# Edge layer of a graph network: one-hots loaded from HBM instead of built, and three-term splits made by truncation in place

### What does this kernel compute?

```python
# layer 2, second half ("sage2" in the kernel)
h = relu(_sage_conv(x, src, dst, w1_l, b1, w1_r, n))
h = relu(_sage_conv(h, src, dst, w2_l, b2, w2_r, n))      # mean over the edges of h[src], two matmuls
x = layernorm(x + (h @ w_lin.T + b_lin))
# layer 3, the edge layer ("edge" in the kernel)
msg_input = concatenate([h[src], e], axis=-1)             # h is x here, e is edge_attr_64
hidden = relu(msg_input @ W1 + b1)
messages = hidden @ W2 + b2
agg = segment_sum(messages, dst, num_segments=n)
x = layernorm(x + relu(concatenate([h, agg], axis=-1) @ W3 + b3))
```

### Which lines change?

The sage2 pass stores each tile's `pick` (128 rows of 7168 bytes) to a tensor in HBM, from SyncE's queue, and VectorE waits for a store before it writes that buffer anew. The edge layer loads `pick` from there instead of building it, in SyncE's queue between two tiles' other loads. In the edge layer the sum of gathered rows and attributes is written in fp32 straight into the tile of terms, and rectified in place. The high term is its upper 16 bits, read by TensorE as bf16 with a stride of two elements; both of ScalarE's casts go. GpSimd subtracts the upper half to get the middle term (fp32, again used by its upper half), and the second difference is made in turn by GpSimd (batches 0 and 2 of a tile) and VectorE (1 and 3).

```diff
@@ cell_pass @@
+            def keep(n):
+                sp.wait_ge(pick_ready, n + 1)
+                sp.dma_start(k.picks[n * P:(n + 1) * P, :], pick[n % 2].rearrange("p n q -> p (n q)")
+                             ).then_inc(kept[n % 2], 16)
...
                     load(i, d)
+                    if keeping and i * PAIR + d > 1:
+                        keep(i * PAIR + d - 2)
...
+                if keeping:
+                    after(dve, kept[b], n // 2 * 16)
@@ edge_cells @@
+        def lowest(eng, n):
+            eng.wait_ge(rested, n + 1)
+            eng.tensor_tensor(term(n, 2), term(n, 1), upper(n, 1), ALU.subtract).then_inc(lowed[n % 2], 1)
...
         def _(sp):
             for d in range(NT):
                 after(sp, hot_ready, 2 * (d - 1))
                 sp.dma_start(rows16[d % 2], ...)
                 after(sp, added, (d - 1) * n_batch)
                 sp.dma_start(attr[d % 2], ...)
+                after(sp, segmented, (d - 1) * n_batch)
+                sp.dma_start(pick[d % 2].rearrange("p n q -> p (n q)"), k.picks[d * P:(d + 1) * P, :]
+                             ).then_inc(picked[d % 2], 16)
...
             for n in range(batches):
-                remainder(n)
-                if n > 0:
-                    lowest(n - 1)
-            lowest(batches - 1)
+                pool.wait_ge(rectified, n + 1)
+                pool.tensor_tensor(term(n, 1), term(n, 0), upper(n, 0), ALU.subtract).then_inc(rested, 1)
+                if n % 2:
+                    lowest(pool, n - 1)
...
-                after(dve, rested, n - 2)
+                after(dve, segmented, n - ring + 1)
...
             for d in range(NT):
+                m = d * n_batch
                 add(d, 0)
-                for half in range(2):
-                    if d + 1 < NT:
-                        hot_half(d + 1, half)
-                    add(d, 1 + half)
+                if d + 1 < NT:
+                    hot_half(d + 1, 0)
+                if d > 0:
+                    lowest(dve, m - 1)
+                add(d, 1)
+                if d + 1 < NT:
+                    hot_half(d + 1, 1)
+                add(d, 2)
+                lowest(dve, m + 1)
                 add(d, 3)
                 if d > 0:
                     finish(d - 1)
-                for half in range(2):
-                    if d + 1 < NT:
-                        pick_half(d + 1, half)
...
-                act.activation(part, part, ACT.Relu).then_inc(rectified, 1)
-                act.wait_ge(rectified, n + 1)
-                act.copy(term(n, 0), t3(part)).then_inc(high, 1)
+                act.activation(term(n, 0), term(n, 0), ACT.Relu).then_inc(rectified, 1)
-            def middles(n):
-                act.wait_ge(rested, n + 1)
-                act.copy(term(n, 1), t3(rest[n % 3][:, 0:width(n)])).then_inc(middle, 1)
...
                 for q in range(lo, hi):
-                    mm = pe.matmul(out, pick[d % 2][:, :, 1 + SPILLS + q], parts[n % ring][:, q - lo, :],
+                    mm = pe.matmul(out, pick[d % 2][:, :, 1 + SPILLS + q], uppers[n % ring][:, q - lo, :, 1],
                                    start=False, stop=False)
```

More of the change, by code:

```diff
@@ L153, in alloc @@
     k.starts = nc.dram_tensor("cell_starts", [BLOCKS, 1], I32).ap()
+    k.picks = nc.dram_tensor("cell_picks", [NT * P, OPS * P], BF16).ap()
     k.attr_edges = nc.dram_tensor("attr_edges", [EP, D], F32).ap()
@@ L1396, in cell_pass @@
         fetched, go = sem("c_fetched"), sem("c_go")
-        attr_in, scattered = ([sem(f"c_{n}{b}") for b in range(2)] for n in ("attr_in", "scattered"))
+        attr_in, scattered, kept = ([sem(f"c_{n}{b}") for b in range(2)] for n in ("attr_in", "scattered", "kept"))
+        keeping = layer == "sage2"
         work = CellWork(nc, k, ctx, sem, layer)
@@ L1472, in _ @@
             assert begun == many
+            if keeping:
+                keep(NT - 2)
+                keep(NT - 1)
+                for b in range(2):
+                    sp.wait_ge(kept[b], 16 * (NT // 2))
         def split(eng, e):
@@ L1708, in edge_cells @@
     with stage(nc) as (ctx, sem):
-        rows_in, attr_in = ([sem(f"e_{n}{b}") for b in range(2)] for n in ("rows_in", "attr_in"))
-        hot_ready, pick_ready, columns_ready = sem("e_hot_ready"), sem("e_pick_ready"), sem("e_columns_ready")
+        rows_in, attr_in, picked = ([sem(f"e_{n}{b}") for b in range(2)] for n in ("rows_in", "attr_in", "picked"))
+        hot_ready = sem("e_hot_ready")
         gathered, added, rectified = sem("e_gathered"), sem("e_added"), sem("e_rectified")
-        high, rested, middle, lowed = sem("e_high"), sem("e_rested"), sem("e_middle"), sem("e_lowed")
-        segmented, summed, chunk_step = sem("e_segmented"), sem("e_summed"), sem("e_chunk_step")
+        rested, lowed = sem("e_rested"), [sem(f"e_lowed{b}") for b in range(2)]
+        segmented, summed = sem("e_segmented"), sem("e_summed")
         fetched, spill_step, go = sem("e_fetched"), sem("e_spill_step"), sem("e_go")
@@ L1723, in piece @@
             return k.room[:, room[0] - n:room[0]]
-        most = max(hi - lo for lo, hi in EDGE_BATCHES) * D
+        most = max(hi - lo for lo, hi in EDGE_BATCHES) * PARTS
         n_batch = len(EDGE_BATCHES)
@@ L1729, in edge_cells @@
         both_rows = piece(CT * P).rearrange("p (t f) -> p t f", f=P)
-        parts = [piece(3 * most // 2) for _ in range(3)]
+        parts = [piece(most)]
         assert room[0] <= NP + WINDOW
@@ L1739, in edge_cells @@
         attr = [free(EDGE_QUADS * D) for _ in range(2)]
-        raw = [free(most) for _ in range(3)]
-        rest = [free(most) for _ in range(3)]
+        parts += [free(most) for _ in range(2)]
         assert 2 * place[0] <= BLOCKS * PITCH
@@ L1747, in corner @@
             return k.bench[:, where[0] - n:where[0]]
-        columns = corner(CT * OPS // 2).bitcast(BF16).rearrange("p (t q) -> p t q", q=OPS)
-        lanes = corner(OPS * P // 2).bitcast(BF16).rearrange("p (n q) -> p n q", q=OPS)
         spill_raw, spill_attr, spill_rest = (corner(SPILLS * D) for _ in range(3))
-        spill_col = corner(BLOCKS * SPILLS).rearrange("p (b h) -> p b h", h=SPILLS)
         spill_parts = corner(SPILLS * PARTS // 2).bitcast(BF16).rearrange("p (h f) -> p h f", h=SPILLS)
-        parts += [corner(3 * most // 2) for _ in range(LAG - 2)]
-        parts = [part.bitcast(BF16).rearrange("p (s f) -> p s f", f=PARTS) for part in parts]
+        parts += [corner(most) for _ in range(LAG - 2)]
         ring = len(parts)
+        uppers = [part.bitcast(BF16).rearrange("p (s f h) -> p s f h", f=PARTS, h=2) for part in parts]
+        parts = [part.rearrange("p (s f) -> p s f", f=PARTS) for part in parts]
         t3 = lambda t: t.rearrange("p (t f) -> p t f", f=D)
         spill_term = lambda n: spill_parts[:, :, n * D:(n + 1) * D]
-        term = lambda n, m: parts[n % ring][:, 0:width(n) // D, m * D:(m + 1) * D]
+        term = lambda n, m: parts[n % ring][:, 0:width(n), m * D:(m + 1) * D]
+        upper = lambda n, m: uppers[n % ring][:, 0:width(n), m * D:(m + 1) * D, 1]
         def width(n):
             lo, hi = EDGE_BATCHES[n % n_batch]
-            return (hi - lo + (n % n_batch == n_batch - 1)) * D
+            return hi - lo + (n % n_batch == n_batch - 1)
         def summed_to(d):
@@ L1811, in _ @@
             work.vector_start(dve)
[L1812 to L1816, removed]
             dve.wait_ge(fetched, 16 * 2 * SPILLS)
@@ L1828, in _ @@
             dve.tensor_tensor(spill_term(2), t3(spill_rest), spill_term(1), ALU.subtract).then_inc(spill_step, 1)
[L1830 to L1835, removed]
             def hot_half(d, half):
@@ L1843, in hot_half @@
                                   ).then_inc(hot_ready, 1)
[L1845 to L1852, removed]
             def add(d, j):
@@ L1860, in add @@
                 dve.wait_ge(gathered, n + 1)
-                after(dve, rested, n - 2)
+                after(dve, segmented, n - ring + 1)
                 if j == n_batch - 1:
-                    dve.tensor_tensor(raw[n % 3][:, wide:wide + D], k.h[:, d * D:(d + 1) * D],
+                    dve.tensor_tensor(parts[n % ring][:, hi - lo, 0:D], k.h[:, d * D:(d + 1) * D],
                                       attr[d % 2][:, QUADS * D:EDGE_QUADS * D], ALU.add)
-                dve.tensor_tensor(raw[n % 3][:, 0:wide], ps_rows[n % 4][:, 0:wide],
-                                  attr[d % 2][:, lo * D:hi * D], ALU.add).then_inc(added, 1)
+                dve.tensor_tensor(parts[n % ring][:, 0:hi - lo, 0:D], t3(ps_rows[n % 4][:, 0:wide]),
+                                  t3(attr[d % 2][:, lo * D:hi * D]), ALU.add).then_inc(added, 1)
             def finish(d):
@@ L1878, in _ @@
                 hot_half(0, half)
-            for half in range(2):
-                pick_half(0, half)
             for d in range(NT):
+                m = d * n_batch
                 add(d, 0)
-                for half in range(2):
-                    if d + 1 < NT:
```

(27 more changed lines are left out.)

### What did one profiled run look like?

How to read it: one execution, slowest core, us unless ns; L and a number is a source line. 1 busy time by engine, 2 the same in 40 slices (tenths; PEclk the granted TensorE clock), 3 DMA queues, 4 the chain that set the end, 5 groups by cost and what they waited for, 6 DMA issues and landing times. The chain is left out here.

```text
span 6811.1 us, 233486 instructions
## 1 busy us (share of the span) xinstructions
PE 4906.5 (72%) x94208; PEld 3778.6 (55%) x94208; DVE 4396.1 (65%) x10013; ACT 3277.5 (48%) x5108; POOL 4156.5 (61%) x4704
## 2 busy tenths in 40 slices
PE   1666666646676736888688887667667679988988
PEld 0443444435555525666566665555555557766766
DVE  4888888864554465454545554777777766656665
ACT  0111111125454426666556654555555568776766
POOL 1777777767777757877777776888888820000000
PEclk9666666668888868999889998788888889999999
DMA  4444444423333324444344443434333324333333
GB/s 99 152 153 154 159 152 152 160 90 132 127 127 127 127 65 138 156 159 156 124 143 140 141 144 110 147 142 143 138 136 143 138 101 144 141 126 124 125 124 104
DMA packets 465502, 913.10 MB, mean 134 GB/s; under 512 B 253697, under 2 KB 256961, under 8 KB 464598
## 3 DMA queue, kind: packets, MB, share of 16 engines
q1 hardware_dynamic: 307876, 776.11, 33.4%
q10 hardware_dynamic: 102994, 68.66, 3.1%
q0 software_dynamic: 53728, 55.00, 2.5%
HBM read 682.61 MB, written 209.77 MB: 131 GB/s over the span
## 5 line engine op out<-in xcount | busy, mean ns | idle before, releaser
L1630 ACT CAST room<-c_ps_rows 128x768 bf16<-128x768 f32 (+1 forms) x3080 | 2333.2, 803 | 1374.9 <-PE c_ps_rows L1658 1329.0
L1511 POOL DMA_INDIRECT attr_cells<-bench,edge_at x1661 | 2037.3, 1227 | 524.1 <-issue 523.8
L1658 PE MATMUL c_ps_rows<-yw_nm,room 128*32 128x192 bf16 (+1 forms) x49000 | 1513.7, 260 | 839.6 <-DVE room L1534 747.3
L1658 PEld LDWEIGHTS c_ps_rows<-yw_nm,room 128*32 128x32 bf16 x49000 | 1008.3, 100 | 1182.8 <-DVE room L1534 574.3
L1680 PE MATMUL c_ps_sum<-room 128*128 128x192 bf16 (+1 forms) x12250 | 1526.6, 264 | 9.7 <-issue 5.7
L1680 PEld LDWEIGHTS c_ps_sum<-room 128*128 128x128 bf16 x12250 | 1180.2, 148 | 265.6 <-issue 261.0
L1537 DVE TENSOR_TENSOR room<-bench 128x3584 bf16<-128x3584 bf16 x490 | 988.1, 2016 | 0.0
L1534 DVE TENSOR_SCALAR room<-room,lane 128x3200 bf16<-128x3200 bf16 x490 | 526.6, 1075 | 436.1 <-DMA room<-cell_src_rows 345.8
L517 POOL TENSOR_TENSOR yw_nm<-yw_nm 128x102 bf16<-128x102 bf16 x1900 | 703.7, 409 | 0.0
L1569 DVE TENSOR_REDUCE bench<-c_ps_sum 128x64 f32<-128x192 f32 x490 | 173.2, 353 | 812.0 <-PE c_ps_sum L1680 811.8
L1053 PE MATMUL s_ps_attr<-mats,h_nm 64*128 64x64 f32 x3328 | 286.0, 322 | 273.9 <-ACT h_nm L865 147.1
(11 more groups left out here) (345 smaller groups left out, 7115.4 us busy)
## 6 DMA issues: line engine op xcount, KB each, us to landing
room<-cell_src_rows SPq DMA_DIRECT2D x490, 800.0 KB, 5.8
attr_cells<-h_nm SPq DMA_DIRECT2D x98, 832.0 KB, 4.7
yw_nm<-attr_cells SPq DMA_DIRECT2D x98, 832.0 KB, 4.5
room<-cell_dst_rows SPq DMA_DIRECT2D x98, 800.0 KB, 4.3
h_nm<-in_attr SPq DMA_DIRECT2D x208, 256.0 KB, 2.7
attr_edges<-h_nm ACTq DMA_DIRECT2D x208, 256.0 KB, 2.6
bench<-attr_edges SPq DMA_DIRECT2D x208, 256.0 KB
attr_cells<-bench,edge_at POOLq DMA_INDIRECT x1661
```

The costliest lines, as they stand in the source:

```text
L1511: pool.indirect_dma_start(k.attr_cells[:, :], bass.IndirectOffsetOnAxis(ap=k.edge_at[:, at_tile:at_tile + 1].bitcast(I32), axis=0), attr[n ...
L1630: act.copy(got[m % 4][:, 0:BATCH * wide].rearrange("p (a c) -> p a c", a=2), ps_rows[m % 2][:, :].rearrange("p (a c) -> p a c", a=2)[:, :, ...
L1658: mm = pe.matmul(ps_rows[m % 2][c * CELL:(c + 1) * CELL, at:at + wide], hot[d % 2][:, cell * CELL:(cell + 1) * CELL], k.parts3[:, cell, 0: ...
```

### What were the times without the change?

| | |
|---|---|
| median of three runs | 6814.27 us |
| the profiled execution | 6812.71 us |
| its span | 6811.1 us |
| mean granted TensorE clock | 0.837 |
| busy over the span | PE 4906.5 us (72%), DVE 4396.1 (65%), ACT 3277.5 (48%), POOL 4156.5 (61%) |
| HBM read, written | 682.61 MB, 209.77 MB |
| adds of the edge layer, first and last start | 4269.6 us, 5462.3 us |

### What happened to the run time?

Run time stayed within half a per cent, down by 0.39%.

The changed kernel takes 6786.78 us (median of six runs, 6780.76 to 6801.08) against 6816.94 us before: a ratio of 0.9961, with a 95% interval of 0.9947 to 0.9974. It is faster, by about 27 us, and not by the 181 us that were forecast.

A forecast was written before the change was run, and what follows sets the result against it. GpSimd's subtractions were taken to pace the old edge layer, and a queue cycle of about 10.2 us a tile the new one. 6814 - 196 + 15 = 6633 us, range 6530 to 6745 us.

The forecast's parts named there:

- the ring: Edge layer: rows land 7.5 us behind the waiting pick load, about 1.5 us of work releases the next; cycle 10.2 us.
- 98 x (12.2 - 10.2): Edge layer: 98 tiles each fall from 12.2 us to the new cycle of 10.2 us, a gain of 196 us.
- GpSimd's eight subtractions: Old edge layer: with ScalarE's casts they set the pace; removing two takes GpSimd from 9.9 to about 7.5 us a tile.
- The price of VectorE's subtractions: Edge layer: VectorE gets two subtractions a tile, some 1.2 us, and still falls to about 7.6 us.
- The stores: Pass before the edge layer: 90 MB stored raises DMA busy from 0.40 to about 0.7, a loss of 15 us.
- The fear that TensorE would read the strided upper halves at half speed: Edge layer: if strided reads run at half speed, the gain shrinks to about 100 us; no chance of its own given.
- The loads' bytes: Edge layer: a tile's three loads, about 2.6 MB, take 7.6 us at 341 GB/s; the queue's order matters more.

### Why was the prediction wrong?

The forecast was 6633 us, a gain of 181 us, in a range of 6530 to 6745; the kernel took 6786.78 us against 6816.94.

**The main cause of the small gain is the order of the loads in one queue.** SyncE asks for the next tile's row indices only after the load of the stored one-hots, and that load waits for the sum of the tile two back. With the rows asked for one tile ahead, and nothing else changed, the kernel took 6655.78 us (ratio 0.9757), so this order costs 131 us of a possible gain of about 160. VectorE's 265.5 us of waiting for the rows then went to nothing. The prediction knew of this order and counted on the ring that it makes; what it had wrong is what the ring left to gain.

**The ring was seen and its length nearly right, though its parts were not.** The prediction described it: the rows land 7.5 us after the load of the one-hots goes out, about 1.5 us of work follow, and the cycle is 10.2 us. These parts make 9.0 us, or 10.4 if the half of the gathering one-hot, 1.36 us, is counted beside the 1.5; neither is 10.2. In the trace the rows came 8.3 us after it in one tile and 7.7 us in the next, and the work behind took 3.0 and 2.5 us: VectorE's half one-hot 1.05 us, its subtraction 0.62, and TensorE's last sums the rest. These two cycles were 11.3 and 10.2 us. Over the layer a plain tile took 10.4 us in the mean, close to the forecast 10.2, with some luck.

**The step that failed is the subtraction "98 x (12.2 - 10.2)".** It sets the cycle of a plain tile against an average over all tiles. Before, the 12.2 us were made of plain tiles of about 11 us and two long ones in each seven. The starts of the attribute loads of the kernel before over one such seven:

```profile
4794.42 0.34 SPq L1778 DMA_DIRECT2D yw_nm<-attr_cells  x1
4811.46 0.33 SPq L1778 DMA_DIRECT2D yw_nm<-attr_cells  x1
4822.27 0.34 SPq L1778 DMA_DIRECT2D yw_nm<-attr_cells  x1
4836.33 0.33 SPq L1778 DMA_DIRECT2D yw_nm<-attr_cells  x1
4847.46 0.34 SPq L1778 DMA_DIRECT2D yw_nm<-attr_cells  x1
```

Steps of 17.0, 10.8, 14.1 and 11.1 us: the long ones hold the layer's matrix products and norms for seven tiles. The starts of the pick loads in the changed kernel, the same place:

```profile
4797.28 0.33 SPq L1801 DMA_DIRECT2D yw_nm<-cell_picks  x1
4815.62 0.33 SPq L1801 DMA_DIRECT2D yw_nm<-cell_picks  x1
4826.42 0.33 SPq L1801 DMA_DIRECT2D yw_nm<-cell_picks  x1
4840.08 0.33 SPq L1801 DMA_DIRECT2D yw_nm<-cell_picks  x1
4851.36 0.33 SPq L1801 DMA_DIRECT2D yw_nm<-cell_picks  x1
```

Steps of 18.3, 10.8, 13.7 and 11.3 us. The whole layer shows the same. From start to start of these loads, in the mean over all the sevens, the two long tiles took 31.2 us together before and 31.1 after, and a plain tile 10.9 us before and 10.4 after. Counted from attribute load to attribute load in both kernels, the four tiles of each seven that are clear of a long one fell from 11.3 to 10.5 us, and the other three took 40.7 us together before and 41.2 after. So the long tiles gained nothing and the plain ones 0.5 to 0.8 us; the average fell from 12.2 to 11.8 us and the edge layer by 35 us, where the sum had 196.

**What paced the old edge layer was half right.** The prediction said GpSimd's eight subtractions, freed by the truncation. With the one-hots loaded, the rows one tile ahead and all eight subtractions kept, the kernel took 6696.6 us (ratio 0.9814), and GpSimd was as busy as before (778 of 950 us) while its busy time for one subtraction fell from 1.265 to 1.107 us. So GpSimd did hold the pace, but its subtractions were long in good part because VectorE's builds of the one-hots ran beside them: 447 of its 784 did, at 1.53 us in the mean against 1.00 us for the rest. How much of the gain is owed to the granted clock, which rose from 0.81 to 0.86 with it, stays open. The truncation by itself, with the one-hots still built, made the kernel slower, 6859.82 us (ratio 1.0054), with VectorE busy 91% of the time. On top of the loaded one-hots, with rows ahead in both, it is worth 41 us (6696.6 to 6655.78).

**The price of VectorE's subtractions was mis-sized.** They were put at 1.2 us a tile and took 2.1. The wider one of a tile, 128x448, took 0.79 us in the mean and 0.62 in the median. The other, 128x384, took 1.27 us in every tile, though 0.55 us at the shortest with the rows one tile ahead. All 98 of these start within 0.1 us of a GpSimd subtraction, for they wait for the same event:

```profile
4840.73 0.93 POOL L1787 TENSOR_TENSOR bench<-bench 128x448 f32<-128x448 f32 x1
4840.80 1.27 DVE L1787 TENSOR_TENSOR room<-room 128x384 f32<-128x384 f32 x1 [0.25 <-POOL room L1816]
```

It does not explain the small gain: the subtraction inside the ring is the wider one, and that took 0.62 us in the cycles above.

**What held.** The stores were put at 15 us, without a sum behind the figure; with the stores alone the kernel was 16 us slower (ratio 1.0024, 8 to 25 us by its interval). The fear that TensorE would read the strided upper halves at half speed was unfounded: the median matmul of the sum took 253 ns in place of 247. The loads' bytes were not the limit: with only two tiles' one-hots loaded and used for all tiles, the kernel took 6647.43 us (ratio 0.9734), no clear difference from the one with the better order.

### What carries over to other kernels?

When a new load joins a queue, look at what stands behind it: a load that waits for the end of a pipeline holds up the ones that feed its start, and these then come late by a whole transfer in every round. Put the loads with the earliest waits first; here that was worth 131 us, over four times what the change itself brought.

A cycle worked out for a plain step has to be set against a plain step of the trace, not against the average of a stretch that also has long ones.

Before work is moved from one engine to another, price it beside the instructions it will run next to, and try each half of a change alone: here one half lost time by itself.

### What did the runs show of the hardware?

- A VectorE subtraction of 128x384 fp32, both inputs in SBUF, took 0.55 us at the shortest and 1.27 us when it started with one of GpSimd's (98 of 98); a GpSimd subtraction of 128x448 took 1.03 us clear of VectorE's build of the gathering one-hot and 1.79 us beside it.
- Building half of the stored one-hots on VectorE (128x1792 bf16, two inputs in SBUF) took 1.57 us in the mean beside a GpSimd subtraction and 1.08 us clear of one; half of the gathering one-hot 1.43 and 1.04 us.
- A matmul with a bf16 operand of 192 columns at a stride of two elements took a median 253 to 254 ns, against 247 to 248 ns packed.
- The granted clock of the edge layer's stretch rose from 0.82 to 0.89 when the wait for rows was gone and TensorE's busy share rose from 73% to 78%; with the split and the one-hots as before it was 0.81 at 70%.
- The DMA engines carried 252 GB/s at a share of 0.69 with the better order, and the same loads 221 GB/s at 0.61 with the worse one. Neither was full.
